# A graph network's last layer: the mix of sums and own rows moved to TensorE

## What was changed

`hs` goes. ScalarE writes, for each block, two 128x128 diagonal matrices (the identity scaled by `fe` and by `fs`), and TensorE adds three products in PSUM: the first diagonal with the sums, the second with the own rows, and a row of ones with the bias. Both factors and the bias are taken 0.8 times; VectorE then makes the leaky step and the residual in two operations, 0.25 m + x and max(m, 0) + that, m being the mix in PSUM. The mix and the mean of a group come one turn of VectorE's loop later than before, and so do the squares, the roots and the final scaling.

```diff
--- before.py
+++ after.py
@@ -1755,15 +1755,20 @@
             chain(v.scalar_tensor_tensor(own, own, 0.2, own, ALU.mult, ALU.max))
 
 
+ABOVE_ZERO = 0.8
+
+
 def tail3(nc, g, O, tab, hn, own, ends, out):
 
     n = len(GROUPS)
     with Space(nc, "l3y") as s:
-        agg, hs = s.sb("agg", [P, NB, W3]), s.sb("hs", [P, 2, GROUP, D])
+        agg, diag = s.sb("agg", [P, NB, W3]), s.sb("diag", [P, 2, GROUP, 2, P])
+        mixed = s.ps("mixed", [P, 2, GROUP, D])
         top, f, t = s.sb("top", [P, NB]), s.sb("f", [P, n, 2, GROUP]), s.sb("t", [P, NB])
         done = Completion3(nc, s, g, O.dst, g.prefix3, ends, s.ps("cps", [P, 4, P]), s.ps("cpr", [P, 2, P]))
         norm = Norm(nc, s, g, "n")
         vs, asked, made, shared, spread, normed, stored = (s.sem(m) for m in ("vs", "fasked", "fmade", "shared", "spread", "normed", "stored"))
+        blended, taken, biased, bias = s.sem("blended"), s.sem("taken"), s.sem("biased"), s.sb("bias", [1, D])
         got = [s.sem(f"got{k}") for k in range(n)]
         with s.block() as block:
             @block.gpsimd
@@ -1774,19 +1779,37 @@
             @block.tensor
             def _(pe):
                 done.on_tensor(pe)
+                pe.wait_ge(biased, 1)
+                for k, group in enumerate(GROUPS):
+                    if k >= 2:
+                        pe.wait_ge(taken, k - 1)
+                    for u, b in enumerate(group):
+                        pe.wait_ge(spread, b + 1)
+                        nc.tensor.matmul(mixed[:, k % 2, u], diag[:, k % 2, u, 0], agg[:, b, 0:D], start=True, stop=False)
+                        nc.tensor.matmul(mixed[:, k % 2, u], diag[:, k % 2, u, 1], hn[:, b, 0:D], start=False, stop=False)
+                        mm = nc.tensor.matmul(mixed[:, k % 2, u], g.ones[0:1, :], bias[:], start=False, stop=True)
+                    mm.then_inc(blended, 1)
 
             @block.vector
             def _(eng):
                 v = nc.vector
                 chain = Chain(eng, vs)
+                v.tensor_scalar(bias[:], tab.bias3[0:1, :], ABOVE_ZERO, None, ALU.mult).then_inc(biased, 1)
                 done.on_vector(eng)
-                for i in range(n + 2):
+                for i in range(n + 3):
                     if i < n:
                         b, w = span(GROUPS[i]), len(GROUPS[i])
                         eng.wait_ge(got[i], 16 * w)
                         chain(v.tensor_tensor(top[:, b], agg[:, b, D], own[:, b], ALU.max))
                         v.tensor_tensor(f[:, i, 0, 0:w], agg[:, b, D], top[:, b], ALU.subtract)
                         v.tensor_tensor(f[:, i, 1, 0:w], own[:, b], top[:, b], ALU.subtract).then_inc(asked, 1)
+                    j = i - 2
+                    if 0 <= j < n:
+                        b, w = span(GROUPS[j]), len(GROUPS[j])
+                        a, out_j = agg[:, b, 0:D], mixed[:, j % 2, 0:w]
+                        eng.wait_ge(blended, j + 1)
+                        chain(v.scalar_tensor_tensor(a, out_j, 0.2 / ABOVE_ZERO, g.x[:, b], ALU.mult, ALU.add))
+                        v.scalar_tensor_tensor(a, out_j, 0.0, a, ALU.max, ALU.add).then_inc(taken, 1)
                     j = i - 1
                     if 0 <= j < n:
                         b, w = span(GROUPS[j]), len(GROUPS[j])
@@ -1795,18 +1818,14 @@
                         chain(v.tensor_tensor(t[:, b], agg[:, b, D + 1], fe, ALU.mult))
                         chain(v.tensor_tensor(t[:, b], t[:, b], fs, ALU.add))
                         chain(v.reciprocal(t[:, b], t[:, b]))
-                        v.tensor_tensor(fs, fs, t[:, b], ALU.mult).then_inc(shared, 1)
-                        chain(v.tensor_tensor(fe, fe, t[:, b], ALU.mult))
-                        a = agg[:, b, 0:D]
-                        chain(v.tensor_tensor(a, a, bc_last(fe, D), ALU.mult))
-                        chain(v.tensor_tensor(a, a, bc_mid(tab.bias3[:], w), ALU.add))
-                        eng.wait_ge(spread, GROUPS[j][-1] + 1)
-                        chain(v.tensor_tensor(a, a, hs[:, j % 2, 0:w], ALU.add))
-                        chain(v.scalar_tensor_tensor(a, a, 0.2, a, ALU.mult, ALU.max))
-                        chain(v.tensor_tensor(a, a, g.x[:, b], ALU.add))
+                        v.scalar_tensor_tensor(f[:, j, :, 0:w], f[:, j, :, 0:w], ABOVE_ZERO, bc_mid(t[:, b], 2), ALU.mult, ALU.mult).then_inc(shared, 1)
+                    j = i - 2
+                    if 0 <= j < n:
+                        a = agg[:, span(GROUPS[j]), 0:D]
+                        eng.wait_ge(taken, j + 1)
                         norm.center(chain, j, a)
                     for at, last in enumerate(ROOTS):
-                        if i - 2 == last:
+                        if i - 3 == last:
                             for k in range(ROOTS[at - 1] + 1 if at else 0, last + 1):
                                 b = span(GROUPS[k])
                                 norm.apply(eng, chain, k, g.x[:, b], agg[:, b, 0:D], normed, at + 1)
@@ -1815,20 +1834,24 @@
             def _(act):
                 c = nc.scalar
                 done.on_scalar(act)
-                for i in range(n + 1):
+                for i in range(n + 2):
                     if i < n:
                         w = len(GROUPS[i])
                         act.wait_ge(asked, i + 1)
                         c.activation(f[:, i, :, 0:w], f[:, i, :, 0:w], ACT.Exp).then_inc(made, 1)
-                        act.wait_ge(shared, i + 1)
-                        if i >= 2:
-                            act.wait_ge(norm.asked, i - 1)
-                        for u, b in enumerate(GROUPS[i]):
-                            c.activation(hs[:, i % 2, u], hn[:, b, 0:D], ACT.Copy, scale=f[:, i, 1, u:u + 1]).then_inc(spread, 1)
-                    if i:
-                        norm.square(act, i - 1, agg[:, span(GROUPS[i - 1]), 0:D])
+                    j = i - 1
+                    if 0 <= j < n:
+                        act.wait_ge(shared, j + 1)
+                        if j >= 2:
+                            act.wait_ge(blended, j - 1)
+                        for u, b in enumerate(GROUPS[j]):
+                            c.activation(diag[:, j % 2, u, 0], g.ident[:], ACT.Copy, scale=f[:, j, 0, u:u + 1])
+                            c.activation(diag[:, j % 2, u, 1], g.ident[:], ACT.Copy, scale=f[:, j, 1, u:u + 1]).then_inc(spread, 1)
+                    j = i - 2
+                    if j >= 0:
+                        norm.square(act, j, agg[:, span(GROUPS[j]), 0:D])
                     for at, last in enumerate(ROOTS):
-                        if i - 1 == last:
+                        if i - 2 == last:
                             norm.root(act, ROOTS[at - 1] + 1 if at else 0, last)
 
             @block.sync
```

## What the kernel has to compute

```python
def _L3_gnn_ref(x, edge_index, W, a_src, a_dst, bias):
    loops = jnp.arange(n)                       # every node is also its own neighbour
    src, dst = concat(edge_index[0], loops), concat(edge_index[1], loops)
    h = x @ W
    e = leaky_relu((h @ a_src)[src] + (h @ a_dst)[dst], 0.2)
    m = segment_max(e, dst)
    ex = exp(e - m[dst])
    alpha = ex / segment_sum(ex, dst)[dst]
    out = segment_sum(h[src] * alpha[:, None], dst) + bias
    return leaky_relu(out, 0.2)
x = _layernorm(x + _L3_gnn_ref(x, ...))
```

## Baseline

| | kernel before |
|---|---|
| median of 3 executions | 6778.67 us |
| the profiled execution: time, span | 6780.58 us, 6778.8 us |
| mean granted TensorE clock | 0.579 |
| busy share of the span | PE 17%, DVE 56%, ACT 16%, POOL 70% |
| first reciprocal (L1797) of `tail3` on the chain of waits | 6681.68 us |
| last piece of the chain | 6770.52 us |

### Profiler output for the unedited kernel

The page is one execution under the profiler, slowest core; times in us unless marked ns, Lnnn a source line. Parts: engine busy times, 40 slices in busy tenths (PEclk is TensorE's granted clock), DMA queues, the critical chain, the costliest instruction groups (busy, mean ns, idle before and its releaser), DMA issues. The chain is left out here.

```text
span 6778.8 us, 29261 instructions
## 1 busy us (share of the span) xinstructions
PE 1146.7 (17%) x5022; PEld 821.2 (12%) x5022; DVE 3783.8 (56%) x7808; ACT 1082.9 (16%) x2657; POOL 4753.1 (70%) x4901
## 2 busy tenths in 40 slices
PE   6445662000000000000167740000000010000000
PEld 5445551000000000000133310000000000000000
DVE  8999997344444434343457777785333353333336
ACT  1044542000000100000044420000000022222223
POOL 0077777777777677777767777777777777777774
PEclk9976555555555555555589975555555555555555
DMA  3091002244444334333359974324434332333332
GB/s 59 1 357 42 2 2 69 58 108 111 108 108 112 105 103 108 102 106 104 89 184 324 345 244 118 118 72 114 108 102 108 102 85 70 106 107 107 107 107 71
DMA packets 555009, 771.97 MB, mean 114 GB/s; under 512 B 120363, under 2 KB 431457, under 8 KB 535369
## 3 DMA queue, kind: packets, MB, share of 16 engines
q0 software_dynamic: 157328, 283.52, 17.6%
q1 hardware_dynamic: 379284, 375.57, 17.6%
q10 hardware_dynamic: 18210, 111.02, 4.2%
HBM read 357.57 MB, written 412.16 MB: 114 GB/s over the span
## 5 line engine op out<-in xcount | busy, mean ns | idle before, releaser
L957 POOL DMA_INDIRECT l2z_rows<-proj,l2z_idx x784 | 764.5, 975 | 250.5 <-issue 238.6
L957 POOL DMA_INDIRECT l0z_rows<-table,l0z_idx x784 | 742.8, 947 | 249.1 <-issue 238.3
L805 POOL DMA_INDIRECT l3z_rows<-table,l3z_idx x784 | 739.8, 944 | 249.4 <-issue 225.5
L2521 POOL DMA_INDIRECT l2s_krow<-table_k,l2s_idx x784 | 746.1, 952 | 239.0 <-issue 239.0
L957 POOL DMA_INDIRECT l1z_rows<-table,l1z_idx x784 | 739.8, 944 | 247.7 <-issue 238.6
L1948 POOL DMA_INDIRECT first_sj<-scores,first_atdst x488 | 512.9, 1051 | 160.3 <-issue 160.3
L2489 PE MATMUL l2s_bank<-l2o_wr,l2s_fed 128*128 128x512 f32 x800 | 387.0, 639 | 121.5 <-ACT l2s_fed L2507 103.9
L990 DVE TENSOR_TENSOR l1z_msg<-l1z_rows,l1z_factors 128x1024 f32<-128x1024 f32 (+1 forms) x50 | 60.0, 1200 | 553.9 <-DMA l1z_rows<-table,l1z_idx 553.9
L990 DVE TENSOR_TENSOR l2z_msg<-l2z_rows,l2z_factors 128x1024 f32<-128x1024 f32 (+1 forms) x50 | 60.0, 1200 | 511.3 <-DMA l2z_rows<-proj,l2z_idx 510.8
L2002 PE MATMUL sd_lfound<-first_terms,sd_lhot 128*128 128x100 f32 x1184 | 276.0, 428 | 266.4 <-ACT sd_lhot L2020 266.4
L776 DVE SCALAR_TENSOR_TENSOR l3z_acc<-l3z_acc,l3z_xx,l3z_msg 128x128 f32<-128x128 f32 x784 | 272.8, 348 | 83.5 <-ACT l3z_msg L795 57.4
(11 more groups left out here) (591 smaller groups left out, 5037.7 us busy)
## 6 DMA issues: line engine op xcount, KB each, us to landing
proj<-l2s_proj ACTq DMA_DIRECT2D x100, 1024.0 KB, 5.2
spread_q<-prep_zero SPq DMA_DIRECT2D x98, 656.0 KB
l2s_zrow<-spread_q SPq DMA_DIRECT2D x98, 656.0 KB
prefix<-l0z_acc SPq DMA_DIRECT2D x196, 256.0 KB
prefix<-l1z_acc SPq DMA_DIRECT2D x196, 256.0 KB
prefix<-l2z_acc SPq DMA_DIRECT2D x196, 256.0 KB
prefix<-l3z_acc SPq DMA_DIRECT2D x48, 1040.0 KB
l0z_rows<-table,l0z_idx POOLq DMA_INDIRECT x784, 2.6
```

The costliest lines, as they stand in the source:

```text
L805: nc.gpsimd.indirect_dma_start(out=rows[:, k % RING, u, :], out_offset=None, in_=table, in_offset=bass.IndirectOffsetOnAxis(ap=idx[:, lo + ...
L957: nc.gpsimd.indirect_dma_start(out=rows[:, k % RING, c * (hi - lo) + u, :], out_offset=None, in_=table, in_offset=bass.IndirectOffsetOnAxi ...
L2521: nc.gpsimd.indirect_dma_start(out=krow[:, m % ring, u, :], out_offset=None, in_=g.table_k, in_offset=bass.IndirectOffsetOnAxis(ap=idx[:, ...
```

## Timing with the edit

The edit cost 0.7% of the run time.

The changed kernel takes 6828.61 us (median of 8 executions, 6825.18 to 6832.38) where the kernel before takes 6781.56 us beside it: a ratio of 1.007, with an interval of 1.0059 to 1.0081. It is about 47 us, or 0.7%, slower. The forecast was 6800 us, 21 us more, in a range of 6783 to 6815: the direction was right and the size was less than half of what was measured.

What follows compares the result with a forecast made beforehand. The prediction took a ring of waits through VectorE, ScalarE and TensorE to bound each group: 12 rings of 8.0 to 8.2 us less 76 us give +21 us, 6800 us, range 6783 to 6815.

Steps and rivals of the forecast that it cites:

- a ring of waits: Per group, VectorE, ScalarE and TensorE wait on each other in turn: 9.2 us at 1.2 GHz, 6.8 at 2.4 GHz.
- two bursts of the final scaling: Final scaling, 6.2 us each in the old path; forecast to lie mostly under TensorE, with 2 us left.
- the last group's mix: Mix of the last group, behind the twelve periods: forecast to add about 2 us.
- The order of the waits: VectorE waits for group j-1's mix and makes two passes before group j's factors, so no mix runs under those passes.
- The terms beside TensorE: Per group: two passes 1.5 us, four small operations 0.8, hand-over and first block's two diagonals 0.8, two hand-overs of 0.1.
- TensorE's term: Twelve float32 products a group, 24 records: about 5.9 us at the low clock, from eight records taking 2.10 us.
- The clock: TensorE's clock, between 1.2 and 2.4 GHz; earlier stages showed 0.77 at 65% busy and 0.58 at 70%.
- a ring of 8.0 to 8.2 us: Period a group chosen between the low-clock and full-clock rings: +21 us, 6800 us.
- The 3.5 us given to TensorE at the full clock: TensorE's part of a group at 2.4 GHz, held by the diagonals: about 3.5 us in a ring of 6.8.
- twelve periods less 76 us: Forecast change in time: 12 rings less 76 us, +34 us at the low clock, +6 at the full one.

## Afterwards

### Why the prediction was wrong in its size

The main cause of the measured 47 us is a ring of waits of 10.54 us a group, where the kernel before had a period of 5.65 us. TensorE holds 7.57 us of it, and 2.97 us of VectorE and ScalarE, the two passes over the mix, the next factors and the first diagonals, lie behind it and not under it. Twelve periods more by 4.89 us are 58.7 us; two bursts of the final scaling of some 6 us each, which used to lie between groups, are now hidden. So the twelve periods take 126.4 us where they took 79.8 with the bursts, 46.6 more; the last group's mix adds 3.2 us behind them, and the stretch is 49.8 us longer in the profile.

- The order of the waits was forecast rightly: VectorE makes the passes of one group before the factors of the next, so that TensorE can't start. When only these two were swapped, the period fell to 7.49 us, TensorE's own time, and the kernel took 6817.89 us beside 6797.81 for the kernel before, a ratio of 1.0034 instead of 1.007: some 24 us less. With the bias product left out and the order kept, the period was still 6.76 us and the kernel took 6790.1 us beside 6780.34: the ring costs even without the slow products.
- The terms beside TensorE were near: passes, factors, hand-overs and first diagonals were forecast at 3.3 us and measured 2.97. VectorE's passes over PSUM take 0.69 us, like those they replace.
- The step that failed is TensorE's term. The forecast took its twelve float32 products, 24 records, as 5.9 us at the low clock, from eight records of another stage that took 2.10 us, all of 128 rows. (Three times 2.10 is 6.3, not 5.9; with 128 rows throughout, the term measured 5.49.) One product in three here has a single row, and each switch between 128 rows and one row adds 0.29 us, as the next weights aren't loaded under the product before: 1.87 us a block, 7.57 us a group. With the same bias product given 128 rows, the products followed at 0.43 us, the period at the same clock was 8.46 us, and the kernel took 6817.65 us beside 6797.81, a ratio of 1.0029, some 28 us less than the changed one. With the one-row columns kept but joined in one product of 512 columns a group, two switches instead of eight, the period was 8.76 us and the kernel took 6808.8 us beside 6780.34: it is not the row's columns that cost.
- The clock was the second half of the same term. The forecast took a ring of 8.0 to 8.2 us, between 9.2 at 1.2 GHz and 6.8 at 2.4 GHz, on the strength of one window 68% busy at 0.77 and another 70% busy at 0.58. The granted clock was 0.50 in every window of the stretch, and those two windows gave no reason to prefer the higher: the low end should have had more weight. Of the 2.4 us by which the ring exceeds the forecast, 1.1 are this choice of the clock, 1.7 the pace of the products, and 0.3 the other way the terms beside TensorE. The 3.5 us given to TensorE at the full clock, held by the diagonals, had no row behind it; with the waits and the bias both changed, twelve products at the full clock took 2.9 us.
- Two small terms missed and nearly cancel. The bursts were given 2 us and cost none: in the turn with the first one the period is 10.54 us too, from 6737.97 to 6748.51. The last group's mix was given 2 us and cost 3.2. With the measured ring in its place the forecast's own sum, twelve periods less 76 us, gives 50.5 us, so the ring is what was wrong.
- With the order of the waits and the rows of the bias both changed, the kernel took 6788.11 us beside 6797.81, a ratio of 0.9989. Moving the work to TensorE was no loss in itself. Each fault alone was worth 31 us of the stretch (30.8 and 31.1), and both together 62.4; by then GpSimd's fetches, at 5.0 us a group, set the pace up to the last groups, so a faster TensorE would gain little more.

The page "TensorE: Matmul & The Clock Gate" of the Trainium skill, section "Step-by-step: what each phase is for", says that TensorE pulls weight loads ahead of running matmuls where the row groups don't conflict or the background buffer is the target, and that the load's time goes by columns, not rows. The second agrees here: the two loads behind a switch take 0.50 us for one row as for 128. The first holds between products of 128 rows (0.43 us for two records, each load 0.21 us ahead) but not at the switch to or from one row, where the loader stands idle for 0.22 us; which of the two conditions fails there no trace shows, and here the measurement decides.

### What to carry to other kernels

When an operation moves to another engine, write down the loop of waits through all engines, and put whatever the next round needs ahead of the wait for this one; a double buffer hid nothing here, as the engine that feeds it waited first. Give a small added product the same rows as its neighbours, or join it into one, rather than put a one-row product between full ones. Size TensorE's part at the lower clock first, with the pace of products of the same shapes, in the same alternation.

### What the runs showed of the hardware

- A change between products of 128 rows and of one row costs 0.29 us at 1.2 GHz (two records at 0.72 instead of 0.43 us), in both directions. Seven of the eight a group were paid in the changed kernel (2.08 us), where one falls into TensorE's wait, and all eight where TensorE had no wait (7.49 us against twelve products at 0.43).
- The clock did not follow the busy share of the records. With one-row products between the others it stayed at 0.50 in windows with TensorE busy for all of their 10 us; with 128 rows throughout and the same ring it was 0.61 to 0.81 at shares of 49 to 70%; with both edits it reached 1.00 at 64 and 66%; without the bias product it was 0.50 at 69 and at 44%, and 0.83 at 34%. A product is shorter at the higher clock, so the share itself falls where the clock rises, and the two can't be read as cause and effect. The page "TensorE: Matmul & The Clock Gate" of the Trainium skill, section "What's actually happening", says that activity releases the throttle; the windows busy to 100% at 0.50 don't agree, if busy is read from the records. Which property of the one-row products holds the clock down was not isolated.
- GpSimd's fetches took a mean of 1054 ns in the kernel before and 944 ns in the changed one, with 944 the median of both. In the kernel before, the longer ones come in pairs under VectorE's five passes (1.39 us from 6688.65 and 1.15 from 6690.35), and not under the burst, where VectorE is busy for 7.15 of 7.5 us and the fetches keep 0.94. So it is not VectorE's load as such; which of its passes does it was not isolated. It was worth nothing here, as nothing waited for the fetches.
